# Two feed-forward stages of a transformer: routing weights brought to all partitions by DMA, a three-pair ring for gate and up, results turned batch by batch

**Profiler page.** One profiled execution on the slowest core, in us unless ns is written; L12 is line 12 of the kernel. 1 busy time (PEld: TensorE's weight loads), 2 busy tenths in 40 slices (PEclk: granted clock), 3 DMA queues, 4 the chain that ended last, 5 costly groups with the idle time before them and its releaser, 6 DMA issues.

```text
span 1260.3 us, 12073 instructions
## 1 busy us (share of the span) xinstructions
PE 1066.9 (85%) x3752; PEld 460.1 (37%) x3752; DVE 633.9 (50%) x1123; ACT 518.1 (41%) x960; POOL 182.4 (14%) x160
## 2 busy tenths in 40 slices
PE   4898989898899999998847958677778999997677
PEld 2354545444222222222514633222224444442333
DVE  3213131332888778641513434799964555552443
ACT  4322222323367767675303435655552222226510
POOL 9000000000000000000173530366620000000000
PEclk9899999998799999998788979799997999999779
DMA  9600000020021212113013420000000000000001
GB/s 191 214 2 0 0 0 0 0 59 23 20 64 39 64 40 64 39 46 91 11 31 89 135 77 0 1 0 1 0 1 0 1 1 0 0 0 0 1 0 33
DMA packets 60307, 42.13 MB, mean 33 GB/s; under 512 B 17352, under 2 KB 57277, under 8 KB 60164
## 3 DMA queue, kind: packets, MB, share of 16 engines
q1 hardware_dynamic: 57956, 38.80, 11.3%
q0 software_dynamic: 2304, 2.76, 0.7%
HBM read 29.59 MB, written 13.67 MB: 34 GB/s over the span
## 4 chain that ended last, share of the span: by engine, by line
PE 61%; DVE 14%; issue 13%; ACT 8%; SPq 2%; DMA 1%; POOL 1%; DVEq 0%; ACTq 0%; POOLq 0%; another core or an unknown queue 0%
PE psum L566 59%; ACT sb_scr L1256 5%; DVE sb_scr L1736 3%; DVE sb_scr L1986 2%; DVE sb_scr L1995 2%; ACT psum L1256 1%; DVE sb_small L1697 1%; PE psum L1028 1%; SPq L347 1%; PE psum L1010 1%; DVE sb_x L1617 0%; DVE sb_h L1600 0%; ACT L1256 0%; DVE sb_scr L1638 0%; DVE sb_scr L1810 0%
## 5 line engine op out<-in xcount | busy, mean ns | idle before, releaser
L1256 ACT ACTIVATE sb_scr<-psum 128x512 f32<-128x512 f32 (+2 forms) x648 | 323.1, 537 | 491.9 <-PE psum L566 386.7
L566 PE MATMUL psum<-sb_h,sb_wide 128*128 (+1 forms) x448 | 226.4, 612 | 0.0
L1736 DVE TENSOR_REDUCE sb_scr<-psum 128x2 f32<-128x1024 f32 x128 | 154.3, 1223 | 43.7 <-PE psum L566 43.1
L566 PE MATMUL psum<-sb_scr,sb_wide 128*128 128x512 f32 x256 | 132.2, 598 | 6.1 <-DVE sb_scr L2057 6.1
L566 PEld LDWEIGHTS psum<-sb_h,sb_wide 128*128 128x128 f32 x448 | 86.0, 196 | 99.4 <-issue 99.0
L534 POOL DMA_INDIRECT expert_in<-sb_scr x32 | 31.2, 975 | 586.1 <-DVE sb_scr L1881 576.7
L1680 DVE TENSOR_SCALAR sb_scr<-psum,sb_b 128x512 f32<-128x512 f32 x48 | 36.0, 751 | 152.9 <-PE psum L566 152.9
L566 PE MATMUL psum<-sb_kstack,sb_qstack 96*128 96x512 bf16 x256 | 100.9, 406 | 6.4 <-DVE sb_scr L1736 6.0
L1256 ACT ACTIVATE sb_scr<-psum,sb_b 128x512 f32<-128x512 f32 x60 | 40.8, 687 | 159.2 <-PE psum L566 159.2
L566 PE MATMUL psum<-sb_qstack,sb_kstack 128*128 128x512 bf16 x256 | 99.1, 392 | 3.5 <-ACT sb_scr L1256 2.0
L566 PE MATMUL psum<-sb_wparts,sb_pick 96*128 96x512 bf16 (+1 forms) x192 | 66.4, 402 | 39.0 <-DVE sb_scr L1995 28.8
(11 more groups left out here) (222 smaller groups left out, 1299.8 us busy)
## 6 DMA issues: line engine op xcount, KB each, us to landing
sb_qstack<-q_bounce SPq DMA_DIRECT2D x48, 96.0 KB
sb_kstack<-k_bounce SPq DMA_DIRECT2D x144, 32.0 KB
expert_in<-sb_scr SPq DMA_DIRECT2D x4, 645.0 KB, 7.2
sb_scr<-expert_in SPq DMA_DIRECT2D x8, 322.5 KB
expert_out<-sb_scr SPq DMA_DIRECT2D x4, 512.0 KB, 5.9
sb_wide<-L_ffn_W SPq DMA_DIRECT2D x2, 1024.0 KB, 7.4
sb_scr<-expert_out SPq DMA_DIRECT2D x8, 256.0 KB, 4.7
q_bounce<-sb_scr SPq DMA_DIRECT2D x12, 128.0 KB, 2.4
```

The costliest lines, as they stand in the source:

```text
L566: return nc.tensor.matmul(out_, w, r, start=start, stop=stop, **kw)
L1256: return nc.scalar.activation(out_, in_, func, **kw)
L1736: v.reduce_max(headmax[:, g % 2, t:t + 2, j], banks, AX.X).then_inc(sem("maxed"), 1)
```

**Timings so far.**

| | before |
|---|---|
| median of 3 runs | 1263.78 us |
| lowest, highest | 1262.1, 1264.51 us |
| the profiled execution's own time | 1262.16 us |
| its span | 1260.3 us |
| granted TensorE clock, mean of the span | 0.929 |
| PE busy | 1066.9 us (85%) |
| DVE busy | 633.9 us (50%) |
| ACT busy | 518.1 us (41%) |
| bytes over the hardware queue | 38.80 MB, 11.3% of 16 engines |

**Reference program.**

```python
# x = x + L2_ffn(layernorm(x)), E = 8 experts, H = 256
logits = jnp.einsum('bsd,de->bse', x, Wg)
top_vals, top_idx = jax.lax.top_k(logits, 2)
probs = jax.nn.softmax(top_vals, axis=-1)
weights = jnp.einsum('bsk,bske->bse', probs, jax.nn.one_hot(top_idx, E))
for e in range(E):
    u = jnp.einsum('bsd,dh->bsh', x, W1[e])
    v = jnp.einsum('bsd,dh->bsh', x, W2[e])
    h = u * jax.nn.sigmoid(u) * v
    y = jnp.einsum('bsh,hd->bsd', h, W3[e])
    out = out + y * weights[..., e][..., None]

# x = x + L3_ffn(layernorm(x)), E = 8 experts
logits = flat @ router_weight.T + router_bias
_, topk_idx = jax.lax.top_k(jax.nn.softmax(logits, axis=-1), 2)
y = jnp.einsum('th,ehk->tek', flat, weight) + bias[None]
out = jnp.take_along_axis(y, topk_idx[:, :, None], axis=1).sum(axis=1)
```

**Modification.** In `L2`, the routing weights stay float32: they are turned on TensorE batch by batch, copied by ScalarE, stored to DRAM by DMA, and each expert's row is loaded back over all 128 partitions (256 KB a load, 32 loads, a ring of eight). The `pick` matmuls are gone. Gate and up have a ring of three pairs of banks; down runs eight steps behind gate and up, the second product six steps behind, on rings of their own; the output bank alternates between two, and the loops over batches are unrolled. The first product is put between the steps of the routing. In `L3`, the selections go the same way in bfloat16 (two loads of 512 KB a batch, two batches held), the output bank alternates, and each batch is turned for the output inside the next batch's matmuls. The router's code that only serves its own caller is split, and the clearing of the parts' buffer falls away. Blank lines are left out of the diff.

```diff
@@ -215,9 +215,10 @@
...
-        gact0 = view(0, 2 * S).rearrange("p (r s) -> p r s", r=2)
-        prod0 = view(2048, 2 * S).rearrange("p (r s) -> p r s", r=2)
-        hid0 = view(4096, 2 * S).rearrange("p (r s) -> p r s", r=2)
+        UP2, PROD2, HID2, SPREAD2, HID_LAG, DOWN_LAG = 3, 8, 3, 8, 6, 8
+        gact2, hid2, turned2, prod2, spread2 = (view(at, n * S).rearrange("p (r s) -> p r s", r=n)
+                                                for at, n in ((0, UP2), (1536, HID2), (3072, NB), (6656, PROD2), (10752, SPREAD2)))
+        NC2, N2 = 2 * E2, NB * 2 * E2
@@ -265,6 +266,9 @@
...
         picked = ring(512, RP)
+        chosen3 = view(6208, NT * E3 // 2, BF16).rearrange("p (t e) -> p t e", t=NT)
+        chosen_rows = view(2560, NB * S // 2, BF16).rearrange("p (b s) -> p b s", b=NB)
+        picks3 = view(10240, E3 * S, BF16).rearrange("p (r e s) -> p r e s", r=2, e=E3)
@@ -281,6 +285,10 @@
...
                                             (("gathered", NB), ("x_loaded", 2), ("y_stored", 2)))
+        weight_rows2 = nc.dram_tensor("weight_rows2", [NB, E2, S], F32, kind="Internal").ap()
+        spread2_loaded = [(group, NB * (STACKS if group in stacked else 16 * PARTS)) for group in stacked + max_stacked]
+        pick_rows3 = nc.dram_tensor("pick_rows3", [NB, E3, S], BF16, kind="Internal").ap()
+        picks3_loaded = [(group, before_ + 16 * (NB * E2 // SPREAD2)) for group, before_ in spread2_loaded]
         ATTN0, FFN0, ATTN1, FFN1, ATTN2, FFN2, ATTN3, FFN3 = range(8)
@@ -497,6 +505,29 @@
...
                     sp.dma_start(gathered[:, ts, k, :], choice_rows[:, ts, k, :]).then_inc(gathered_sem[b], 16)
+            for n in range(NB * E2):
+                b, e = divmod(n, E2)
+                if e == 0:
+                    sp.wait_ge(sem("turned2_ready"), b + 1)
+                    sp.dma_start(weight_rows2[b], turned2[0:E2, b, :]).then_inc(sem("rows2_stored"), 16)
+                    sp.wait_ge(sem("rows2_stored"), 16 * (b + 1))
+                if n >= SPREAD2:
+                    sp.wait_ge(sem("hid2_ready"), 2 * (n - SPREAD2) + 2)
+                sp.dma_start(spread2[:, n % SPREAD2, :], weight_rows2[b, e:e + 1, :].broadcast_to([P, S])).then_inc(spread2_loaded[n % SPREAD2][0], 16)
+            for b in range(NB):
+                sp.wait_ge(sem("rows3_ready"), b + 1)
+                sp.dma_start(pick_rows3[b], chosen_rows[0:E3, b, :]).then_inc(sem("rows3_stored"), 16)
+                sp.wait_ge(sem("rows3_stored"), 16 * (b + 1))
+                if b >= 2:
+                    sp.wait_ge(sem("picked_ready"), (b - 1) * E3)
+                for k in range(2):
+                    es = slice(k * E3 // 2, (k + 1) * E3 // 2)
+                    sp.dma_start(picks3[:, b % 2, es, :], pick_rows3[b:b + 1, es, :].broadcast_to([P, E3 // 2, S])).then_inc(
+                        picks3_loaded[2 * b + k][0], 16)
@@ -1144,50 +1164,45 @@
...
             score_tokens(wg2[:], E2, 6)
-            NC = 2 * E2
-            def up2(b, i):
+            def up2(n):
+                b, i = divmod(n, NC2)
                 e, k = divmod(i, 2)
-                s0 = 2 * (i % 2)
+                if n >= UP2:
+                    pe.wait_ge(sem("prod2_ready"), n - UP2 + 1)
+                s0 = 2 * (n % UP2)
                 mm(bank(s0), w1_2[:, e, k * P:(k + 1) * P], h[:, b, :])
...
-            for i in range(2):
-                up2(0, i)
-            turn_weights(1, 4)
-            def down2(b, i):
+            def turn_weights2(b):
+                if b == 0:
+                    pe.wait_ge(sem("route_weights"), 1)
+                else:
+                    pe.wait_ge(sem("turned2_ready"), b)
+                for t in range(TT):
+                    m = nc.tensor.transpose(psum[0:E2, 6, t * P:(t + 1) * P], weight2[:, b * TT + t, :], eye[:])
+                m.then_inc(sem("weights_turned2"), 1)
+            def down2(n):
+                b, i = divmod(n, NC2)
                 e, k = divmod(i, 2)
-                pe.wait_ge(sem("hid2_ready"), b * NC + i + 1)
-                m = mm(bank(7), w3_2[:, e, k, :], hid0[:, i % 2, :], i == 0, i == NC - 1)
-                m.then_inc(sem("down2_done"), 1)
-            def experts2(b, begin):
-                for i in range(NC):
-                    e, k = divmod(i, 2)
-                    if i >= 2 or not begin:
-                        pe.wait_ge(sem("gact2_ready"), b * NC + i - 1)
-                        pe.wait_ge(sem("prod2_ready"), b * NC + i - 1)
-                        up2(b, i)
-                    if k == 0:
-                        if e >= 2 or not begin:
-                            pe.wait_ge(sem("hid2_ready"), b * NC + 2 * (e - 1))
-                        mm(bank(4 + e % 2), pick[:, e, :], wparts[:, b, :]).then_inc(sem("weights_spread"), 1)
-                    if i == 1 and not begin:
-                        pe.wait_ge(x_ready, x_before(FFN2) + b)
-                    if i >= 1:
-                        down2(b, i - 1)
-                    elif not begin:
-                        down2(b - 1, NC - 1)
-            experts2(0, True)
-            with pe.Fori(1, NB) as b:
-                experts2(b, False)
-            down2(NB - 1, NC - 1)
+                pe.wait_ge(sem("hid2_ready"), n + 1)
+                if i == 0 and b == 1:
+                    pe.wait_ge(sem("turned2_ready"), NB)
+                if i == 0 and b >= 2:
+                    pe.wait_ge(x_ready, x_before(FFN2) + b - 1)
+                mm(bank(7 - b % 2), w3_2[:, e, k, :], hid2[:, n % HID2, :], i == 0, i == NC2 - 1).then_inc(sem("down2_done"), 1)
+            for n in range(N2 + DOWN_LAG):
+                if n < N2:
+                    up2(n)
+                if 4 <= n < 4 + NB:
+                    turn_weights2(n - 4)
+                if n >= DOWN_LAG:
+                    down2(n - DOWN_LAG)
@@ -1211,40 +1226,30 @@
...
             score_tokens(wT[:, WROUT3, 0:E3], E3, 0, router3_row)
-            turn_weights(2, 1)
-            def add_expert(b, e):
-                pe.wait_ge(sem("picked_ready"), b * E3 + e + 1)
-                mm(bank(7), w_e3[:, e, :], picked[:, e % RP, :], False, e == E3 - 1).then_inc(sem("y3_added"), 1)
-            def experts3(b, begin):
-                for e in range(E3):
-                    if e >= RP or not begin:
-                        pe.wait_ge(sem("picked_ready"), b * E3 + e - RP + 1)
-                    mm(bank(3 + e % RP), pick[:, e, :], wparts[:, b, :]).then_inc(sem("weights_spread"), 1)
-                    if e == 2:
-                        if not begin:
-                            pe.wait_ge(x_ready, x_before(FFN3) + b)
-                        mm(bank(7), bias3[0:E3, :], sel3[0:E3, b, :], True, False)
-                    if e >= 2:
-                        add_expert(b, e - 2)
-                    elif not begin:
-                        add_expert(b - 1, E3 - 2 + e)
-            experts3(0, True)
-            with pe.Fori(1, NB) as b:
-                experts3(b, False)
-            for e in range(E3 - 2, E3):
-                add_expert(NB - 1, e)
-            pe.wait_ge(x_ready, x_before(FFN3 + 1))
-            for b in range(NB):
+            pe.wait_ge(sem("route_weights"), 2)
+            for b in range(NB):
+                for t in range(TT):
+                    m = mm(psum[0:E3, 1 + b, t * P:(t + 1) * P], chosen3[:, b * TT + t, :], eye_b[:], skip_group_check=True)
+                m.then_inc(sem("rows3_turned"), 1)
+            def turn_out(b):
+                pe.wait_ge(x_ready, x_before(FFN3) + b + 1)
                 for t in range(TT):
...
                 m.then_inc(sem("x_turned"), 1)
+            for b in range(NB):
+                pe.wait_ge(sem("rows3_ready"), b + 1)
+                if b >= 2:
+                    pe.wait_ge(x_ready, x_before(FFN3) + b - 1)
+                mm(bank(7 - 2 * (b % 2)), bias3[0:E3, :], sel3[0:E3, b, :], True, False)
+                for e in range(E3):
+                    pe.wait_ge(sem("picked_ready"), b * E3 + e + 1)
+                    mm(bank(7 - 2 * (b % 2)), w_e3[:, e, :], picked[:, e % RP, :], False, e == E3 - 1).then_inc(sem("y3_added"), 1)
+                    if e == 3 and b >= 1:
+                        turn_out(b - 1)
+            turn_out(NB - 1)
@@ -1511,25 +1516,22 @@
...
-            def copy_parts(k, at):
-                for b in range(NB):
-                    act.wait_ge(sem("route_weights_turned"), NB * (k - 1) + b + 1)
-                    if k == 2:
-                        f(sel3[0:E3, b, :], psum[0:E3, at + b, :], ACT.Copy)
-                    f(wparts[:, b, :], psum[0:KSTACK, at + b, :], ACT.Copy).then_inc(sem("route_parts"), 1)
             layer_norm(FFN2)
...
             f(sum1, peak1, ACT.Exp).then_inc(sem("act_setup"), 1)
-            copy_parts(1, 4)
-            NC = 2 * E2
-            with act.Fori(0, NB) as b:
-                for i in range(NC):
-                    act.wait_ge(sem("up2_done"), b * NC + i + 1)
-                    if i >= 2:
```

(109 more changed lines are left out.)

**Estimate beforehand.** Both stages were taken as bound by TensorE. Net gains of 16 us in the third feed-forward and 6 us in the last, summed as 22 to 24 us less than 1263.8, gave 1240 us, range 1230 to 1250 us.

**After the run.** The edit saved 2.6% of the run time.

The changed kernel takes 1231.39 us (median of 4 runs, 1227.57 to 1234.27) against 1263.49 us of the kernel before on the same chip (4 runs, 1262.1 to 1264.51). The ratio is 0.9743, 95% interval 0.9718 to 0.9768: 32 us less.

What follows compares the result with a forecast made beforehand.

Steps and rivals of the forecast that it cites:

- the first weights' trip: Third feed-forward: turn, copy, store and 256 KB load take about 10 us against a lead of eight pairs; 2 us stall.
- the clock in the last feed-forward: Last feed-forward: the first batch stays in low clock for as long as before.
- the end: After the last feed-forward: turning only the last batch at the end saves 1 us.
- TensorE sets both stages: Third and last feed-forward: PE busy for 43.23 of 43.80 us and 9.94 of 10.70 us a batch.
- Bridging the routing: Third feed-forward's start: three pairs in flight and products inside the routing give 6 us of earlier work, 3 us of clock.
- The last feed-forward and the end: Last feed-forward: 7.5 us for three batches, 1.7 in the first, first selections 4 us later, end 1 us; net 6 us.
- The way to a slower end: Spreading loads do not overlap: 32 at 6.2 us take 198 us against the stage's 175; kernel near 1281 us; slower, chance 0.04.

Runs made afterwards that it cites:

- three timed variants: Changed kernel with the last feed-forward put back: 1246.3 us; with 32 spread matmuls put back in the third: 1233.43 us; with two pairs of banks: 1230.7 us.
- the one that was 8.7 us ahead: Changed kernel with 32 spread matmuls put back in the third feed-forward, result unused: 1233.43 us, ratio 0.9777.

**Why the prediction was right, and what it mis-sized.**

The forecast was 1240 us, 22 to 24 us less, with 1230 to 1250 us as the range. Measured were 1231.39 us, 32 us less: faster, and in the main by the mechanism that was forecast, but only 1.4 us inside the range. Three terms of the sum were too small a gain or too high a price (the first weights' trip, the clock in the last feed-forward, the end), and no large one erred the other way.

**The main cause.** The kernel went from 1263.49 to 1231.39 us because TensorE, which sets both stages, no longer does the spreading matmuls and, in the third feed-forward, hardly ever waits. Between the same two instructions the third feed-forward takes 19.2 us less (195.1 to 176.0 us), the last one 9.4 us less (62.5 to 53.1 us), and the end after the last addition 2.7 us less (7.5 to 4.8 us). With the 32 spreads of one stage put back into the changed kernel, on top of everything else, the third feed-forward took 6.9 us more and the last one 6.5 us more: 0.21 us each, nothing hidden. That is 13.4 us of the 31.3, shown by runs. With only the third feed-forward changed the kernel took 1246.3 us, so the gains come stage by stage.

**TensorE sets both stages: right.** The prediction set TensorE's busy time in one batch of each stage side by side (43.23 and 9.94 us) and gave a batch of the third feed-forward 41.0 us; it takes 41.2, with PE busy throughout. One reading in this step was wrong without bearing on the sum: with the 96 and 18 half matmuls that it counted, each beside 8 spreads, the two rows give 0.28 us a spread and not 0.23 (that comes out with 97 and 19). With the spreads put back a batch took 1.76 us more, 0.22 us a spread. For a batch of the last feed-forward the prediction gave 7.7 us and 0.5 us of turns; the trace has 8.56 us, 0.44 of them turns. So the gain of a batch there was forecast at 2.5 us and came out at 2.1.

**Bridging the routing: right in size, but not by the third pair of banks.** The prediction named three pairs in flight and products inside the routing, 6 us of work done earlier and 3 us of clock. The third stage's 19.2 us, less 6.9 for spreads, 2.5 for three stops (43.8 less the 43.0 us that a batch takes with the spreads put back) and 1.1 for a shorter wait at the end (1.4 to 0.3 us), plus 1.7 for four turns of 0.43 us, leave 10.4 us for the start, by subtraction. Rows of the kernel before name 9.8 of them: TensorE's waits of 1.7, 1.5 and 3.0 us, which are gone; the 4.9 us at half clock behind them (965.1 to 970.0 us), 2.5 us lost; and 16 bfloat16 turns of the old weights, 1.1 us, which the prediction had not set against the new turns. But with two pairs of banks in place of three and all else as changed, the stage took 169.7 us from its first gate matmul, against 169.6: the third pair gave nothing. What is left to bridge the gap is the other part of the rewrite: gate and up go on without waiting for the weights, which are wanted eight steps further on, and the first product sits among the routing steps. With that distance cut from eight steps to five, TensorE waited 3.9 us and the stage took 6.3 us more. What the place of the first product is worth by itself no run shows.

**A stall of 2 us for the first weights: it did not come.** This is a term of the sum that was mis-sized, because the trip was. The prediction put turn, copy, store and load at about 10 us; from the first turn (965.46 us) to the first weighted product (971.44 us) it was 6.0 us. The store was issued at 966.75 us and the loads from 968.23 us on; the down matmul was due only at 974.08 us. A rule in the Trainium skill, "DMA: Bandwidth & Descriptors", Rules for kernel authors, says to issue a DMA early and wait late, so that the fixed cost overlaps with compute. By that rule the trip costs nothing while the distance is long enough; the trace at eight steps agrees (no wait), and the run at five steps shows what it costs when it isn't.

**The last feed-forward and the end: the term that missed.** The prediction gave them 6 us together; they gave 12.1 (9.4 and 2.7). The trip through DRAM cost 3.0 us (7.0 in place of 4.0 from the copies to the first matmul), near the 4 it had. Two things were too small. It took the first batch to stay in low clock for as long as before. Before, 1206 to 1213 us ran at a clock of 0.55, 3.2 us lost, and a later window (1240 to 1260 us) at 0.91, 1.8 us lost; after, 1191.2 to 1198 us ran at 0.75, 1.7 us lost. That is 3.3 us that the sum did not have. The clock came up about 22 us after the stage's first score matmul in both traces (1212.3 and 1194.6 us), and the later start of the matmuls after the change left fewer of them ahead of it. (In the kernel with only the third feed-forward changed it was 24 us.) And the end gave 2.7 us where 1 was forecast: with all four batches turned at the end, and all else as changed, it was 7.6 us again, 1.5 us of the difference in turns and copies and 1.3 us behind the last copy, where one store is in flight in place of four. The net worth of turning batch by batch is 1.7 us, since the twelve turns inside the stage cost 1.1 us there. The 9.4 us before the end are 6.5 for spreads and 3.3 for the clock, less 1.1 for turns and 3.0 for the trip, and 3.7 that are left, by subtraction. Of these, 2.3 us are three stops for a batch's addition, which stand among TensorE's waits before and not after, and about 1 us, by estimate, is the first batch's bias matmuls, which now run inside the trip (2.0 us at half clock, from 1185.4 us on). The rest is open.

**The loads do not set the pace: right.** The way to a slower end was loads at 6.2 us each, one after the other. The first eight were issued within 3.7 us and moved 224 GB/s together; in a later batch of the third feed-forward, with eight loads of 256 KB, the DMA engines were busy for 17 to 19% at 52 GB/s. TensorE waited for no load in the third feed-forward, and in the last one for the first only.

**What no sum could hold.** Code that is the same in both kernels took 3.1 us more before the third feed-forward and 1.6 us less behind it in the two profiled executions. The three parts above add up to 31.3 us, near the 32.1 us between the medians.

**What to carry to other kernels.**

When an engine is busy for nearly all of a stage, ask which of its work another path could do, and price it at its full time; here a 0.21 us matmul that only copies a row to all partitions was worth moving to DMA, although the trip from the issue of the store to the first product took 4.7 us: the consumer stood eight steps behind, and so nothing waited for it. Give a late-coming operand distance in the order of the program, in steps of the engine that sets the stage, and count the clock behind an idle stretch into the price of too little. Before a ring is made deeper, try the kernel with the shallower one: here a third pair of banks bought nothing.

**What the runs showed of the hardware.**

The time of the same instructions differed from one profiled execution to the next by more than some of the effects in question. The first score matmul of the third feed-forward, with only untouched code ahead of it, started at 945.16, 948.23, 947.60, 939.49, 943.94, 948.10, 948.80 and 945.14 us in the eight profiled executions, one for each kernel: 9 us apart. Whether such an offset belongs to the kernel or to the execution, one trace each can't tell; the four executions of one kernel lay between 3.9 and 8.4 us apart in the changed kernel and its three timed variants. In the execution that reached it first, the run of matmuls behind the first load phase began at 45.27 us, in the changed kernel's at 47.36 us. In the changed kernel 32 score matmuls took 6.51 us at a granted clock of 0.55, in the kernel with two pairs of banks the same took 4.76 us at 0.78.

The granted clock is the part of this that the rows show: 0.92 before and 0.88 after over the first 45 us; from 45 to 320 us 0.96 in the changed kernel and 0.98 in the one that was 8.7 us ahead, about 5 us of the 8.7 by estimate (0.02 of 275 us); and in one kernel two batches of the same matmuls took 12.4 us at 0.86 and 10.7 us at 1.00. The Trainium skill, "TensorE: Matmul & The Clock Gate", Part 1: The HAM clock gate, says that the array's clock is held at half by default and released by activity, and that the point of release varies from run to run; the traces agree in that the score matmuls ran at 0.55 in one and at 0.78 in another. Therefore the kernel with the spreads put back in the third feed-forward looked like plus 2 us by its median and was plus 6.9 us in its stage. How the other microseconds of the 9 arise was not isolated.
